# A graph layer in pairs of batches: convolution in nine products of short filters, support and distance features by rows

**Profiler page.** One profiled execution on the slowest core, in us unless ns is written; L12 is line 12 of the kernel. 1 busy time (PEld: TensorE's weight loads), 2 busy tenths in 40 slices (PEclk: granted clock), 3 DMA queues, 4 the chain that ended last, 5 costly groups with the idle time before them and its releaser, 6 DMA issues.

```text
span 465.1 us, 7897 instructions
## 1 busy us (share of the span) xinstructions
PE 446.0 (96%) x2516; PEld 362.8 (78%) x2516; DVE 370.0 (80%) x1000; ACT 341.9 (74%) x821; POOL 145.4 (31%) x140
## 2 busy tenths in 40 slices
PE   7889999899999999999999999999999999999891
PEld 3349888697988879797887879798887979788780
DVE  4787588997969878696977879696987869697765
ACT  5799997788769595857859585776959585785834
POOL 2240464423234142422324142322414242232301
PEclk9999999999999999999999999999999999999996
DMA  8640702030221203031121204012121303000001
GB/s 256 243 146 1 225 2 92 17 119 0 51 86 45 90 23 112 0 96 40 45 90 45 90 0 135 0 52 83 45 90 30 106 0 108 27 23 0 25 0 45
DMA packets 29406, 31.24 MB, mean 67 GB/s; under 512 B 1232, under 2 KB 19408, under 8 KB 29264
## 3 DMA queue, kind: packets, MB, share of 16 engines
q1 hardware_dynamic: 29392, 31.08, 20.8%
HBM read 26.88 MB, written 4.19 MB: 67 GB/s over the span
## 4 chain that ended last, share of the span: by engine, by line
PE 86%; DVE 7%; ACT 3%; DMA 2%; issue 1%; SPq 1%; ACTq 0%; POOL 0%; DVEq 0%; POOLq 0%
PE bank_c L1022 21%; PE bank_p L988 10%; PE bank_p L1022 10%; PE bank_a L979 5%; PE bank_a L978 5%; PE bank_a L980 5%; PE bank_y L978 4%; PE bank_y L980 4%; PE bank_y L979 4%; PE bank_a L1028 4%; PE bank_w L1049 3%; DMA w_st<-in_w_conv 2%; PE bank_x L1001 1%; PE bank_p L978 1%; PE bank_p L979 1%; PE bank_p L980 1%
## 5 line engine op out<-in xcount | busy, mean ns | idle before, releaser
L988 PE MATMUL bank_p<-adj_sb,xt 128*128 128x512 f32 x128 | 57.7, 594 | 2.1 <-POOL xt L330 1.5
L519 ACT ACTIVATE am_hi<-e 128x512 fp32r<-128x512 f32 x64 | 39.7, 638 | 25.1 <-DVE e L850 25.1
L452 ACT ACTIVATE x_rows<-y,nbias,rstd 128x128 f32<-128x128 f32 x64 | 26.4, 484 | 35.0 <-DVE nbias L764 34.9
L363 POOL TENSOR_TENSOR rstd<-ve,neg_half_pow 128x4 f32<-128x4 f32 (+1 forms) x17 | 16.5, 971 | 113.7 <-DVE ve L759 113.7
L352 POOL TENSOR_TENSOR rstd<-ve,neg_half_pow 128x4 f32<-128x4 f32 x16 | 22.0, 1372 | 85.7 <-DVE ve L759 85.7
L1022 PE MATMUL bank_c<-h_hi,conv_hi 128*128 128x256 f32 x288 | 46.7, 306 | 0.7 <-DVE h_lo L814 0.7
L1022 PEld LDWEIGHTS bank_c<-h_hi,conv_hi 128*128 128x128 f32 x288 | 37.5, 189 | 8.1 <-issue 7.2
L988 PEld LDWEIGHTS bank_p<-adj_sb,xt 128*128 128x128 f32 x128 | 23.1, 190 | 26.0 <-issue 26.0
L850 DVE TENSOR_TENSOR e<-e,adj_sb 128x512 f32<-128x512 f32 x64 | 42.3, 683 | 0.7 <-ACT e L515 0.7
L854 DVE TENSOR_TENSOR am_lo<-e,am_hi 128x512 fp32r<-128x512 f32 x64 | 41.1, 683 | 0.8 <-ACT am_hi L519 0.7
L1022 PE MATMUL bank_c<-h_lo,conv_hi 128*128 128x256 f32 x288 | 41.0, 287 | 0.0
(11 more groups left out here) (189 smaller groups left out, 1253.0 us busy)
## 6 DMA issues: line engine op xcount, KB each, us to landing
adj_sb<-in_adj_t SPq DMA_DIRECT2D x16, 1024.0 KB, 5.3
x_rows<-in_x SPq DMA_DIRECT2D x16, 256.0 KB, 2.9
out<-y_out SPq DMA_DIRECT2D x15, 256.0 KB, 2.3
w_st<-in_w_conv SPq DMA_DIRECT2D x1, 1088.0 KB, 9.7
gru_st<-in_w_gru SPq DMA_DIRECT2D x1, 576.0 KB, 7.8
x_early<-in_x SPq DMA_DIRECT2D x2, 256.0 KB, 7.6
bmsg<-in_b_msg SPq DMA_DIRECT2D x1, 256.0 KB, 13.5
out<-y_out SPq DMA_DIRECT2D x2, 128.0 KB, 1.8
```

Of the source, the lines that this page charges most:

```text
L452: act.activation(x1_rows[par][:, t, :], y1[:, t, :], ACT.Identity, bias=nbias1[:, t:t + 1], scale=rstd1[:, t:t + 1]).then_inc(S["x1_done"], 1)
L519: act.activation(am_hi[:, t, :], e[:, t, :], ACT.Copy).then_inc(S["amhi_done"], 1)
L988: last = pe.matmul(bank_p[:], xt[:, t, :], adj_sb[par][:, t, :], start=t == 0, stop=t == T - 1)
```

**Old kernel.**

- time, median of 3 (range): 466.49 us (466.37 to 467.07)
- the profiled execution, own time: 466.88 us
- its span: 465.1 us
- TensorE matmul busy: 446.0 us (96%)
- TensorE weight load busy: 362.8 us (78%)
- VectorE busy: 370.0 us (80%)
- ScalarE busy: 341.9 us (74%)
- GpSimd busy: 145.4 us (31%)
- mean granted TensorE clock: 0.991

**Reference program.**

```python
# block 1, per batch: x (512,128), adj (512,512)
t  = adj @ (artanh(|x|) * x / |x|)                 # the support product
x1 = layernorm(x + project(tanh(|t|) * t / |t|))
# block 2
h    = relu(bn1(conv1(x1.T)))                      # 1x1 convolution
xc   = relu(bn2(conv2(h)) + x1.T).T                # 17 taps, 128 -> 128 channels
s    = x1 @ w_se.T + b_se                          # 3 features
A    = exp(-(|s_i|^2 + |s_j|^2 - 2 s_i.s_j)) * adj
nmp  = A @ relu(x1 @ w_msg.T + b_msg)
gi   = concat(xc, nmp) @ w_ih.T + b_ih;  gh = x1 @ w_hh.T + b_hh
r, z = sigmoid(gi_r + gh_r), sigmoid(gi_z + gh_z)
n    = tanh(gi_n + r * gh_n)
out  = layernorm(x1 + (1 - z) * n + z * x1)
```

**Modification.** A step now takes two batches, a and b, with the front parts of the next two and the tail of the last. The convolution is split twice, so each level has even, odd and shared products: nine products of 4 or 5 taps, 41 taps in all, each over 128 to 130 columns of both batches at once. Their recombination is done by one ScalarE copy, VectorE and GpSimd. The support product takes tiles of the adjacency as weights and leaves rows, so the row transposes go. The three features are further columns of the message product; their high and low parts are laid out by rows and transposed into the factors of the distance matmul. The residual of the second block is added before the output transpose, and the second normalization reads PSUM. Statistics and powers are taken once per pair. There are four adjacency buffers instead of two, and every engine's order is written anew. The host's layout of rows changes: row 4p+t stands in partition p.

```diff
-            def front_support(n, par, loaded):
...
-                    last = pe.matmul(bank_p[:], xt[:, t, :], adj_sb[par][:, t, :], start=t == 0, stop=t == T - 1)
-            def front_rows(n):
...
-                    last = pe.transpose(bank_x[:, t * 128:(t + 1) * 128], supp[:, t * 128:(t + 1) * 128], ident[:])
+            def front_support(n):
...
+                for t in range(T):
+                    for j in range(T):
+                        last = pe.matmul(bank_s[:, tile(t)], adj_sb[n % 4][:, j, tile(t)], xt[:, j, :], start=j == 0,
+                                         stop=j == T - 1)
...
-                passes(bank_y[:], small_hi[:, 1, :], small_lo[:, 1, :], xh[:], xl[:]).then_inc(S["se_done"], 1)
...
-                    ins = pe.matmul(bank_w[:, tile], x1t[par][:, tile], small_st[:, 2, :], start=True, stop=True)
+            def main_msg(b):
...
+                    last = pe.matmul(out_ap, x1t[b // 2 % 2][:, i, tile(t)], w_st[:, 128:128 + MS], start=True, stop=True)
+            def main_factors(b):
...
+                    last = pe.transpose((bank_y if i else bank_d[0])[0:2 * SIDE, tile(t)], uv[:, i * T + t, :].bitcast(F32),
+                                        ident[:])
...
-            def conv_part(b, p, which):
...
-                taps, columns = (HT - 1, COMMON) if p == 0 else (HT, HALF)
+PRODUCTS = [(0, 0), (0, 1), (1, 0), (1, 1), (SUM, SUM), (SUM, 0), (SUM, 1), (0, SUM), (1, SUM)]
+TAP_COUNT = [5, 5, 5, 5, 4, 4, 5, 4, 4]
+WIDTH = [128, 128, 128, 128, 130, 130, 128, 130, 130]
+            def product(k, index, which):
+                p, g = PRODUCTS[index]
+                out_ap = both(product_bank[index], index)
...
+                taps = TAP_COUNT[index]
+                for s in range(taps):
+                    last = pe.matmul(out_ap, w[:, FIRST_TAP[index] + s, :], v[:, p, g, :, s:s + WIDTH[index]],
+                                     start=which == 0 and s == 0, stop=which == 2 and s == taps - 1)
...
-            def main_q(b):
...
-            def main_dab(b):
...
-            def tail_y2(t, par, part=WHOLE, bank=bank_w):
...
+            def main_sums_low(b):
...
+                dve.tensor_tensor(h_lo[:, 0:2, SUM, i, DATA], h[:, 0:2, SUM, i, DATA], h_hi[:, 0:2, SUM, i, DATA].bitcast(F32),
+                                  ALU.subtract)
+                dve.tensor_tensor(h_lo[:, SUM, :, i, DATA], h[:, SUM, :, i, DATA], h_hi[:, SUM, :, i, DATA].bitcast(F32),
+                                  ALU.subtract).then_inc(S["hslo_done"], 1)
+            def conv_u0(k):
...
+            def conv_u1(k):
...
+            def conv_v(k, a):
...
+            def conv_out(k, a):
...
+                for g in range(2):
+                    ins = dve.scalar_tensor_tensor(v[:, :, g, :], both(bank_p[a], (P00, P01)[g]), der[:, W_SC2:W_SC2 + 1],
+                                                   v[:, :, g, :], ALU.mult, ALU.add)
...
+            keep_clock(10)
+            front_support(0)
+            keep_clock(3)
+            front_support(1)
+            pe.wait_ge(S["prep_ident"], 16)
+            keep_clock(10)
+            front_x1t(0, bank_d[0])
+            front_x1t(1, bank_d[1])
...
+            def step(k):
+                a, b, c, d = range(2 * k, 2 * k + 4)
...
+                main_conv1(a)
+                main_msg(a)
+                main_conv1(b)
+                main_msg(b)
+                if more:
+                    front_support(c)
+                main_factors(a)
+                product(k, P10, 0)
+                if k > 0:
+                    tail_rows(pa)
+                dist(a, 0)
+                product(k, P00, 0)
...
+                product(k, P11, 0)
+                if more:
+                    front_support(d)
+                product(k, P11, 1)
...
+                nmp(a, 3)
+                gate_x(a, 1)
+                nmp(b, 0)
...
+                gate_n(b, 2)
+
+            for k in range(PAIRS):
+                step(k)
+            tail_rows(B - 2)
+            tail_rows(B - 1)
```

More of the change, by code:

```diff
@@ L26, with build @@
 ARTANH_MAX = float(np.float32(1 - 1e-07))
[L29 to L36, removed]
+SUM = 2
+COLS = 134
+LEFT = 2
+DATA = slice(LEFT, LEFT + 128)
+PRODUCTS = [(0, 0), (0, 1), (1, 0), (1, 1), (SUM, SUM), (SUM, 0), (SUM, 1), (0, SUM), (1, SUM)]
+TAP_COUNT = [5, 5, 5, 5, 4, 4, 5, 4, 4]
+FIRST_TAP = [0, 5, 10, 15, 20, 24, 28, 33, 37]
+ALL_TAPS = 41
+WIDTH = [128, 128, 128, 128, 130, 130, 128, 130, 130]
+P00, P01, P10, P11, CC, C0, C1, PC0, PC1 = range(9)
+KINDS = 8
+ROWS = KINDS * SE
+SIDE = 32
+WAVES = [0, 2, 4, B]
+CHUNKS = 6
+CHUNK = 2
+BY_VECTOR = 4
 SERIES_BELOW = 0.25
 SERIES = [1.0 / (2 * k + 1) for k in range(8)]
[L42 to L81, removed]
+(V_G1, V_B1, V_M1, V_V1, V_G2, V_B2, V_M2, V_V2, V_IR, V_IZ, V_IN, V_HR, V_HZ, V_HN) = range(14)
+N_VEC = 14
+(W_SC1, W_BI1, W_SC2, W_BI2, W_HR, W_HZ, W_HHN) = range(7)
+W_VE, W_RSTD = 7, 9
+N_DER = 11
+def build(nc, x, adj_t, w_conv2, w_gru, w_small, vectors, b_ms, ident_in, out):
     with ExitStack() as ctx:
@@ L133, in build @@
[L133 to L142, removed]
+        squares = sb("squares", [128, T, 128])
+        ss, norm0, norm, rnorm, th, fac = [[sb(f"{name}{i}", [128, T]) for i in range(2)]
+                                           for name in "ss norm0 norm rnorm th fac".split()]
@@ L143, in build @@
+        y1 = sb("y1", [128, 2 * T, 128])
+        st1 = sb("st1", [128, 2 * T, 6])
+        st2 = sb("st2", [128, 2 * T, 6])
+        mv1 = sb("mv1", [128, 4, 2 * T])
+        mv2 = sb("mv2", [128, 4, 2 * T])
+        ve1, rstd1, nbias1, ve2, rstd2, nbias2 = [sb(name, [128, 2 * T]) for name in
+                                                  "ve1 rstd1 nbias1 ve2 rstd2 nbias2".split()]
+        x1t = [sb(f"x1t{j}", [128, 2, N]) for j in range(2)]
         x1t_hi = [sb(f"x1t_hi{i}", [128, N], F32R) for i in range(2)]
@@ L144, in build @@
         x1t_lo = [sb(f"x1t_lo{i}", [128, N], F32R) for i in range(2)]
[L145 to L149, removed]
+        uv = sb("uv", [128, 2 * T, 2 * SIDE], F32R)
+        half = sb("half", [128, 2 * T, SE])
+        da = [sb(f"da{i}", [128, N], F32R) for i in range(2)]
+        db = [sb(f"db{i}", [128, N], F32R) for i in range(2)]
+        msg_hi = sb("msg_hi", [128, 2 * T, 128], F32R)
@@ L217, in build @@
-        S = {n: sem(n) for n in names}
[L219 to L233, removed]
+        e, am_lo = over("e", "am_lo", [128, 2, T, N])
@@ L286, in _ @@
[L286 to L298 removed]
+            for c in range(3):
+                load_ahead(c)
@@ new lines, in _ @@
+            load_adj(3)
+            load_x(2)
+            load_x(3)
+            for c in range(3, CHUNKS):
+                load_ahead(c)
+            for k in range(PAIRS):
+                if k < PAIRS - 2:
+                    load_x(2 * k + 4)
+                    load_adj(2 * k + 4)
+                if k > 0:
+                    store(2 * k - 2)
+                    store(2 * k - 1)
+                if k < PAIRS - 2:
+                    load_x(2 * k + 5)
+                    load_adj(2 * k + 5)
@@ L395, in _ @@
-            step(B - 1, 1, front=False)
-            for part in PARTS:
-                tail_pow(B - 1, part)
+            front_xt(2)
+            filter_shared()
+            def step(k):
+                a, b, c, d = range(2 * k, 2 * k + 4)
+                pa, pb = a - 2, b - 2
+                more = k < PAIRS - 1
+                sums(a)
+                if k > 0:
+                    tail_x(pb)
+                sums(b)
+                if more:
+                    front_pow_norm(c)
+                if k > 0:
+                    tail_pow(k)
+                if more:
+                    front_xt(d)
+                if 0 < k < PAIRS - 2:
+                    front_xt(c + 2)
+                if more:
+                    front_pow_norm(d)
+                conv_x(k, 0)
+                conv_x(k, 1)
+                if more:
+                    front_pow_rstd(k + 1)
+                if k == 0:
+                    roots(2)
+                tail_x(a)
+                if k == 0:
+                    front_xt(4)
@@ new lines, in _ @@
+            for i in range(2):
+                act.wait_ge(S[f"x_in{i}"], 16)
+                sum_squares(x_sq[i], x_rows[i], i * T, T)
+            logs(0)
+            tanh_table()
+            for i in range(2):
+                act.wait_ge(S[f"x_early{i}"], 16)
+                sum_squares(x_early[i], x_early[i], (2 + i) * T, T)
+            logs(1)
+            tanh_table()
+            front_squares(0)
+            act.wait_ge(S["prep_small"], 16)
+            act.activation(c1_hi[:], w_st[:, 0:128], ACT.Copy).then_inc(S["c1_hi_done"], 1)
@@ L624, in _ @@
-            for part in PARTS:
-                tail_r(B - 1, part)
-            for part in PARTS:
-                tail_n(B - 1, part)
-                tail_z(B - 1, part)
-            tail_out(B - 2, 0, 8 * (B - 1) - 8)
-            for part in PARTS:
```

(268 more changed lines are left out.)

1343 lines of the change are left out of this document (680 added, 663 removed).

**Outcome.** New time over old: 1.0758, so slower.

The kernel takes 502.0 us (median of 4, 500.08 to 503.84) instead of 466.48: 1.0758 times the time before, with a 95% interval of 1.0717 to 1.0800. The profiled execution took 503.84 us, its span is 501.9 us.

A forecast was written before the change was run, and what follows sets the result against it. The prediction took TensorE to bound the steady part. From 466.5 us it took off 34 for TensorE's saving and added 8 (2 for stalls, 6 for start and end), giving about 440 us, range 425 to 459.

The forecast's parts named there:

- a saving of TensorE in each pair of batches: Steady part: fewer convolution, feature and transpose slots, 24.4 instead of 26.56 us per batch, minus 34 us over sixteen batches.
- an allowance for stalls: Whole kernel: 2 us in all, for more handovers in fixed order with VectorE busy some 87% of a batch.
- an allowance for start and end: Two front ends, 41 filter taps to split and a last pair draining without halves: another 6 us.
- VectorE's busy time: Per batch: some work lost, recombination and low parts gained, estimated at about 21 us.
- The rival named in the forecast: VectorE's order, slowed by GpSimd, makes TensorE wait over 5 us per pair; about 475 us; chance of slower 0.12.

**Why the prediction was wrong.**

The forecast was 440 us, faster; the kernel took 502.0. Its sum had three parts, and they fared differently: a saving of TensorE in each pair of batches, an allowance for stalls, and an allowance for start and end.

The saving of TensorE was nearly right. It was put at 4.3 us per pair (48.8 instead of 53.1), from slots of 0.120 us per filter tap, 0.111 per matmul of 128 columns in the support product (32 of them stand in for 8 of 512 columns), and 0.69 for the dropped feature matmuls. In a middle pair at full clock TensorE is now busy for 49.2 us instead of 53.1, which is 3.9 less.

The allowance of 2 us in all for stalls was the first step that failed. In the six middle pairs alone TensorE waits 19.9 us, 12.4 of them for the features of the distance product, and in five of the six the granted clock falls to 1.2 GHz behind a wait; these five take 0.9 to 1.7 us longer than the sixth. So the six pairs take 322.4 us where six pairs of batches took 320.4. The forecast had VectorE's busy time nearly right (21 us per batch foreseen; 45.1 per pair measured, and 42.4 with GpSimd held as told below), but judged its room by the sum. What counted was one chain of tiny instructions with TensorE behind it. GpSimd's additions and subtractions of 256 to 512 elements ran in the middle of that chain, and VectorE's instructions of 24 and 48 elements took 0.73 to 1.28 us and ended with GpSimd's. With GpSimd made to wait until the features are written, the same instructions took 0.18 to 0.20 us and the kernel 488.8 us, 13.2 less. With TensorE's transposes of the features put behind three products instead, and one low part of VectorE moved ahead, the wait broke up into others and the kernel took 493.7. The Trainium skill, page "SBUF — State Buffer", section "Who interferes with whom", says that a VectorE instruction with two SBUF inputs contends with a GpSimd instruction that reads SBUF. The same section of the Trainium skill says that casts can run in VectorE's two-port modes, and that in these the one that issues later waits for the whole of the other. This trace agrees in the times: the 24-element cast took 1.28 us beside GpSimd and 0.19 alone. In which mode it ran, no run here shows.

The 6 us for start and end were the second step that failed, and the larger one: of the 36.8 us between the two profiled spans, the start, the first pair and the last pair hold 34.7. With the forecast's own terms set on the stretches measured before the change, the six middle pairs would have taken some 297 us and the rest some 142 (estimates: 4.2 us saved per pair, 2 us for stalls, 6 us for start and end); they took 322.4 and 179.5. So 25 us were missed in the middle and 37 at the ends. **The main cause of the slower time is that the start, the first pair and the last pair became 34.7 us longer, while late VectorE work, held up by GpSimd, and the clock falls behind the waits used up the saving of the middle pairs.**

- Start, 16.6 us longer. The forecast counted two fronts (the support product and first normalization of two batches), but not that the first pair cannot begin before both are done, nor that the second stood behind the first: its support product waited 6.0 us for the one PSUM bank, which VectorE freed only after a first level of filters, and then ran mostly at half clock (6.55 us instead of 3.7). With a bank of its own and the filters behind both fronts the first pair began 9.4 us earlier and the kernel took 493.0 us. With VectorE's order alone it began 3.8 us earlier and the kernel took 500.0, a gain that is not clear of the spread of the runs.
- First pair, 13.5 us longer. The forecast had no term for the statistics of the twelve later batches. They stood in the first two batches before the change too, on ScalarE and without a wait of TensorE. Now two thirds are VectorE's, and both engines have them, and a load that ScalarE waits 3.1 us for, in front of work that TensorE needs. Without these statistics and their loads the first pair fell from 66.0 to 57.4 us and the kernel took 494.1. What is left there is mainly the splitting of 41 taps and of the gate weights: TensorE waited 1.3 and 2.9 us for these.
- End, 4.6 us longer for the last pair with its drain. TensorE waits 5.8 us there for the features, with no support product ahead of them. With GpSimd held this wait was 2.7 us and the stretch 63.4 us instead of 67.1, where it took 62.4 before the change; so most of this part is the same hold of VectorE as in the middle pairs. From TensorE's last gate matmul to the end are 17 us instead of 11, with whole tiles where halves were taken before; that the whole tiles are the reason is not shown, as no run changed it.

Single edits so gave back 9.4, 8.7 and 3.7 us of the 34.7. No run undid the other 13 us, and whether working in pairs must cost them stays open. With GpSimd held, the statistics left out and VectorE's order at the start changed together, the kernel took 474.3 us: the gains add up, and the middle pairs, at 309.3 us, are then 11 us faster than before the change. The rival named in the forecast, VectorE's order slowed by GpSimd at over 5 us per pair, was the right mechanism with nearly the right size (3.3 us of waits and up to 1.7 us for the clock per pair). Its 475 us was still 27 too low, as it left no more for the ends than the forecast did (eight pairs at 5 us are already 40 on top of 440).

**What to carry to other kernels.**

Where an engine is full, the saving in its slots can be read from the trace: here it came out within a tenth (3.9 us per pair of 4.3 foreseen). Before such a saving is counted, the new chain that feeds the engine has to be walked instruction by instruction, and every instruction of it that can run beside GpSimd on SBUF operands priced at up to the length of the GpSimd instruction. This change put more in flight, and the fill and the first step grew by 16.6 and 13.5 us, against 4 us of saving in a steady step: write down what must be done before the first full step can start, and what the first step alone carries, and price these in the same way as the steady step. Work that cost nothing in its old place in the first step can cost much in a new order.

**What the runs showed of the hardware that was not expected.**

Five of the six middle pairs have a wait of TensorE of 2.2 to 2.3 us for the features, in stretches that are otherwise nearly full; in four of these the granted clock fell to 1.2 GHz behind it, in one it did not. In the sixth pair it fell behind a wait of 1.95 us. With GpSimd held, when no wait was over 0.8 us from the third pair to the last but one, it stayed at 2.4 GHz there. And the hold between VectorE and GpSimd goes both ways: the same GpSimd product (128x512) took 1.04 us at 239.04 in the changed kernel, and 3.72 us at 245.71, among VectorE's low parts and products of 512 elements. The other middle pairs that have both show 1.04 and 3.96 to 3.97 us.
